# Moving the router of a batch into the next batch's attention, and gathers ahead of scatters

### What does this kernel compute?

```python
h = _layernorm(x) * (1 + ca) + sa
x = x + ga * attention(h)                # 16 heads of 16, causal
h = _layernorm(x) * (1 + cb) + sb
scores = sigmoid(h @ router_weight.T)    # 16 experts in 4 groups
masked = best 2 groups of (scores + router_bias)
_, topk_idx = lax.top_k(masked, 4)
w = scores at topk_idx, divided by their sum, times 2.5
x = x + gb * sum over the 4 experts of w * (silu(h @ gate.T) * (h @ up.T)) @ down.T
```

### What was edited?

Steps 0 to 24 of batch b-1's router leave the tail and stand in twelve small parts between the row maxima of pairs 0 to 2 of batch b; `rank`, `place_tokens` and `tile_table` stand in pair 3. Gathers stand in pairs 0 to 3, scatters in pairs 4 to 6, `table_out` and `rows_table` in pair 6, and the new part's first expert slot in the tail of its first batch. The weighing stands in pairs 6 and 7, two tiles each. There are four gather buffers in place of two. Seven batches are combined within the loop and nine behind it. The last batch's router stands behind all of its tail. The diff, cut to its core, by engine:

```diff
@@ ROUTER_PARTS and the plan
+ROUTER_PARTS = (((0, 1, 2), (3, 4), (5, 6, 7, 8), (9, 10, 11, 12, 13)),
+                ((14,), (15,), (16, 17), (18,)),
+                ((19,), (20,), (21, 22), (23, 24)))
-TAIL_PLACES = (4, 1)
-MORE_PLACES = (7, 3)
-BEGIN_PAIR = 4
-END_PAIR = 3
-SECOND_IN_PAIR = (7, 6)
+TAIL_PLACES = (4, 7)
+MORE_PLACES = (1, 3, 5, 6)
+BEGIN_PLACE = 4
+END_PAIR = 6
+RANK_PAIR = 3
+YG_BUFS = 4
+SCATTERS = {8: (0, 1, 2), 9: (3, 4, 5), 10: (6, 7, 8), 11: (9, 10, 11), 12: (12, 13), 13: (14, 15)}
...
-        pairs = [(b, p) for b in range(first, end) for p in range(PAIRS) if b > first or p > BEGIN_PAIR]
+        pairs = [(b, p) for b in range(first + 1, end) for p in range(PAIRS)]
...
-        wanted += [(b, PAIRS, u) for u in TAIL_PLACES for b in range(first, end)]
-        wanted += [(b, PAIRS, u) for u in MORE_PLACES for b in range(first, end)]
-        wanted += [(b, p, 1) for p in SECOND_IN_PAIR for b in range(first, end)]
+        for u in TAIL_PLACES + MORE_PLACES:
+            wanted += [(b, PAIRS, u) for b in range(first, end) if b > first or u >= BEGIN_PLACE]
...
-        if PART_OF[pending[0]] <= PART_OF[b] - 2:
+        behind = PART_OF[b] - PART_OF[pending[0]]
+        if behind >= 3 or behind == 2 and b > PART_FIRST[PART_OF[b]]:
             combines[b] = pending.pop(0)
...
-        yg = sb("yg", [P, 2, TOP_K, DIM])
+        yg = sb("yg", [P, YG_BUFS, TOP_K, DIM])
@@ sync, batch(b)
-                    if first and p == 1:
-                        fill_pads(k - 1)
-                    if first and p == BEGIN_PAIR:
-                        if k >= 2:
-                            store_rows(FIRST_DUO[k - 1] - 1)
-                        part_begin(k - 1)
-                    if b in COMBINE and p in (4, 5):
-                        load_residual(COMBINE[b], p - 4)
+                    if b in COMBINE and p == 6:
+                        load_residual(COMBINE[b], 0)
+                        load_residual(COMBINE[b], 1)
                     for q in PAIR_SLOTS.get((b, p), []):
                         slot(q)
-                    if b in COMBINE and p >= 6:
-                        store_out(COMBINE[b], p - 6)
-                        load_residual(COMBINE[b], p - 4)
+                    if first and p == 5:
+                        fill_pads(k - 1)
+                    if first and k >= 2 and p == END_PAIR:
+                        store_rows(FIRST_DUO[k - 1] - 1)
                 for u in range(TAIL_SLOTS):
+                    if first and u == BEGIN_PLACE:
+                        part_begin(k - 1)
                     if (b, u) in TAIL_SLOT:
                         slot(TAIL_SLOT[b, u])
-                    if b in COMBINE and u in (2, 4):
-                        store_out(COMBINE[b], 1 + u // 2)
+                    if b in COMBINE and u in (0, 1):
+                        store_out(COMBINE[b], u)
+                        load_residual(COMBINE[b], 2 + u)
+                    if b in COMBINE and u in (4, 6):
+                        store_out(COMBINE[b], u // 2)
@@ tensor, values(b, g, 0)
                     if g == 0:
                         pe.wait_ge(v_ready.sem, v_ready.at(b, TILES))
-                        if b:
-                            pe.wait_ge(placed.sem, placed.at(b - 1, 1))
-                        if b and PART_OF[b] != PART_OF[b - 1]:
-                            pe.wait_ge(table_ready.sem, PART_OF[b])
+                    if g == 1 and b:
+                        pe.wait_ge(placed.sem, placed.at(b - 1, 1))
+                    if g == 2 and b and PART_OF[b] != PART_OF[b - 1]:
+                        pe.wait_ge(table_ready.sem, PART_OF[b])
@@ tensor, attention(b)
                     step(h1, 0)
+                    if p == RANK_PAIR and b:
+                        pe.wait_ge(ot_ready.sem, ot_ready.at(b, 1))
+                        rank(b - 1)
...
-                    if p == 0 and b and PART_OF[b] != PART_OF[b - 1]:
+                    if p == 5 and b and PART_OF[b] != PART_OF[b - 1]:
+                        pe.wait_ge(ot_ready.sem, ot_ready.at(b, 2))
                         table_rows(PART_OF[b - 1])
...
-                    if p == BEGIN_PAIR and b and PART_OF[b] != PART_OF[b - 1]:
-                        part_begin(PART_OF[b - 1])
@@ tensor, tail(b) (scalar: the same move of part_begin)
+                if b and PART_OF[b] != PART_OF[b - 1]:
+                    part_begin(PART_OF[b - 1])
                 tail_unit(8)
...
-                rank(b)
-                if more:
                     fill_s(n, 1, 0)
@@ tensor, after the last batch
+            rank(LAST)
+            pe.wait_ge(placed.sem, placed.at(LAST, 1))
             table_rows(len(PARTS) - 1)
@@ vector, attention(b)
-                    if p == 1 and b and PART_OF[b] != PART_OF[b - 1]:
+                    first = b and PART_OF[b] != PART_OF[b - 1]
+
+                    def router_part(i):
+                        if b and p < len(ROUTER_PARTS):
+                            route(b - 1, *ROUTER_PARTS[p][i])
+
+                    if first and p == 6:
                         table_out(PART_OF[b - 1])
-                    if p == 3 and b and PART_OF[b] != PART_OF[b - 1]:
-                        rows_table(PART_OF[b - 1])
                     if ahead:
                         row_max(b, p + 2, 0)
                     if p + 1 < PAIRS:
                         maxima_in(b, p + 1)
+                    router_part(0)
                     if ahead:
                         row_max(b, p + 2, 1)
                         row_max(b, p + 2, 2)
                     if slots:
                         gate(slots[0])
+                    router_part(1)
                     if ahead:
                         row_max(b, p + 2, 3)
                     if slots:
                         up(slots[0])
+                    router_part(2)
                     if ahead:
                         row_max(b, p + 2, 4)
                         row_max(b, p + 2, 5)
                         maxima(b, p + 2)
-                    if len(slots) == 2:
-                        gate(slots[1])
-                        up(slots[1])
-                    if b in COMBINE and p >= 5:
-                        weigh(COMBINE[b], p - 5)
+                    router_part(3)
+                    if p == RANK_PAIR and b:
+                        place_tokens(b - 1)
+                        if first:
+                            tile_table(PART_OF[b - 1])
                     if b < LAST:
                         if p == 4:
                             norm1(b + 1, True)
-                        if p == 5:
+                        if p == 6:
                             norm1(b + 1, False)
...
+                    if first and p == 6:
+                        rows_table(PART_OF[b - 1])
+                    if b in COMBINE and p >= 6:
+                        weigh(COMBINE[b], 2 * p - 12)
+                        weigh(COMBINE[b], 2 * p - 11)
@@ vector, tail(b)
-                if b in COMBINE:
-                    weigh(COMBINE[b], 3)
...
-                route(b, 0, 1, 2)
                 units(10)
-                route(b, 3, 4, 5, 6, 7, 8, 9, 10)
                 units(11)
-                route(b, 11, 12, 13)
                 units(12)
-                route(b, 14, 15)
                 if more:
                     row_max(n, 0, 0)
-                route(b, 16)
                 units(13)
-                route(b, 17, 18)
                 if more:
                     row_max(n, 0, 1)
-                units(14)
-                route(b, 19, 20, 21)
-                if more:
                     row_max(n, 0, 2)
                     row_max(n, 0, 3)
-                units(15)
-                route(b, 22, 23, 24)
+                units(14)
                 if more:
                     for k in range(4, S_FILLS - 1):
                         row_max(n, 0, k)
                     maxima(n, 0)
-                place_tokens(b)
+                units(15)
...
-                k = PART_OF[b]
-                if b == PART_FIRST[k] + PARTS[k] - 1:
-                    tile_table(k)
@@ vector, after the last batch
+            route(LAST, *range(25))
+            place_tokens(LAST)
+            tile_table(len(PARTS) - 1)
             table_out(len(PARTS) - 1)
@@ gpsimd
-                if n >= 2:
-                    po.wait_ge(out_ready.sem, n - 1)
+                if n >= YG_BUFS:
+                    po.wait_ge(out_ready.sem, n - YG_BUFS + 1)
...
             def attention(b):
-                for p in range(PAIRS):
-                    c = COMBINE.get(b)
-                    if c is not None and p >= 6:
-                        add_stream(c, p - 6)
-                    for i in range(2):
-                        if b and p < TILES:
-                            scatter(b - 1, p, (2 * i, 2 * i + 1))
-                        if c is not None and p >= TILES:
-                            gather(c, p - TILES, (2 * i, 2 * i + 1))
```

(33 more changed lines are left out.)

### Where does the old version spend its time?

How to read it: one execution, slowest core, us unless ns; L and a number is a source line. 1 busy time by engine, 2 the same in 40 slices (tenths; PEclk the granted TensorE clock), 3 DMA queues, 4 the chain that set the end, 5 groups by cost and what they waited for, 6 DMA issues and landing times. The chain is left out here.

```text
span 2491.3 us, 37895 instructions
## 1 busy us (share of the span) xinstructions
PE 2095.4 (84%) x11408; PEld 1314.0 (53%) x11408; DVE 1443.7 (58%) x3602; ACT 996.8 (40%) x2036; POOL 887.1 (36%) x1242
## 2 busy tenths in 40 slices
PE   6988888888899999988898999988998989648840
PEld 4454545454656555555555565554656565436520
DVE  3555556566564646466666656576666666524445
ACT  2333343423445444434344454444454544314420
POOL 1114141414141313225253443535262534343346
PEclk8676767677989898978999898989899999869975
DMA  5010101112131213124233223334232424256655
GB/s 188 1 39 30 39 31 38 38 33 79 42 113 50 95 43 98 56 68 129 77 117 98 93 72 113 91 98 123 79 115 73 130 64 130 72 161 196 189 154 142
DMA packets 172241, 223.89 MB, mean 90 GB/s; under 512 B 21872, under 2 KB 151552, under 8 KB 170512
## 3 DMA queue, kind: packets, MB, share of 16 engines
q1 hardware_dynamic: 147472, 154.33, 19.8%
q0 software_dynamic: 24576, 67.14, 8.7%
HBM read 129.03 MB, written 100.75 MB: 92 GB/s over the span
## 5 line engine op out<-in xcount | busy, mean ns | idle before, releaser
L974 ACT ACTIVATE probs<-ps_t 128x512 f32<-128x512 f32 (+1 forms) x768 | 399.2, 526 | 657.7 <-PE ps_t L577 650.1
L583 PE MATMUL ps_s<-KT,QT 64*128 64x256 f32 (+2 forms) x1024 | 450.1, 483 | 39.9 <-DVE mmax L1219 17.1
L577 PE MATMUL ps_t<-QT,KT 64*128 64x256 f32 (+2 forms) x1024 | 404.3, 444 | 58.6 <-DVE mmax L1219 45.6
L1219 DVE TENSOR_REDUCE mmax<-ps_s 128x1 f32<-128x512 f32 (+1 forms) x512 | 316.4, 620 | 223.3 <-PE ps_s L587 209.4
L1775 POOL DMA_INDIRECT sorted_x<-h_tok,place_u x256 | 253.8, 991 | 362.3 <-DVE place_u L1522 297.8
L635 PE MATMUL ps_m<-w_exp,hT 128*128 x1280 | 354.0, 410 | 12.4 <-issue 10.2
L1752 POOL TENSOR_SCALAR_AFFINE_SELECT probs<-probs 128x384 f32<-128x384 f32 x256 | 135.3, 529 | 546.9 <-ACT probs L974 546.2
L1791 POOL DMA_INDIRECT yg<-sorted_y,row_y x256 | 250.8, 980 | 200.8 <-DVE xc L1281 105.9
L577 PEld LDWEIGHTS ps_t<-QT,KT 64*128 64x128 f32 x1024 | 190.5, 210 | 247.6 <-issue 196.3
L635 PEld LDWEIGHTS ps_m<-w_exp,hT 128*128 128x128 f32 x1280 | 231.2, 200 | 67.5 <-issue 43.9
L583 PEld LDWEIGHTS ps_s<-KT,QT 64*128 64x128 f32 x1024 | 209.3, 227 | 81.7 <-DVE mmax L1219 35.6
(11 more groups left out here) (175 smaller groups left out, 2981.5 us busy)
## 6 DMA issues: line engine op xcount, KB each, us to landing
xs<-sorted_x SPq DMA_DIRECT2D x320, 128.0 KB
sorted_y<-ye SPq DMA_DIRECT2D x160, 256.0 KB
x_in<-x SPq DMA_DIRECT2D x16, 512.0 KB, 4.4
x<-x SPq DMA_DIRECT2D x16, 512.0 KB, 3.9
x_dram<-x SPq DMA_DIRECT2D x16, 512.0 KB, 5.3
sorted_x<-zeros SPq DMA_DIRECT2D x64, 128.0 KB
xc<-x_dram SPq DMA_DIRECT2D x64, 128.0 KB
y<-xc SPq DMA_DIRECT2D x64, 128.0 KB, 2.6
```

The lines of the kernel that those rows point to most:

```text
L577: t_last = mm(t_bank[:, at:at + SEQ - q0], KT[t_rows, t_pair, kt * P:(kt + 1) * P], QT[t_rows, t_pair, q0:SEQ], start=True, stop=True)
L583: mm(s_bank[:, at:at + n], QT[s_rows, p, qt * P:(qt + 1) * P], KT[s_rows, p, 0:n], start=True, stop=False, skip_group_check=True)
L974: nc.scalar.activation(probs[:, h % PROB_BUFS, at:at + n], ps_t[:, f % 2, 0:n], ACT.Exp, scale=SCALE)\
L1219: ins = nc.vector.tensor_reduce(mmax[:, h, qt:qt + 1], ps_s[:, f % 2, 0:(qt + 1) * P], AX_X, ALU.max)
```

### How long did it take before?

| what | value |
| --- | --- |
| median of 3 runs | 2490.45 us (2488.4 to 2493.85) |
| profiled execution, its own time | 2493.37 us |
| its span | 2491.3 us |
| TensorE busy | 2095.4 us (84%) |
| VectorE busy | 1443.7 us (58%) |
| ScalarE busy | 996.8 us (40%) |
| GpSimd busy | 887.1 us (36%) |
| granted TensorE clock, mean | 0.852 |

### What did the forecast say?

The prediction took TensorE to bound the kernel up to the end of the batches. It summed -37 - 15 + 20 = -32 us, with about -5 and +5 us at the end, to 2458 us, range 2415 to 2495 us.

### What happened to the run time?

The edit cost 0.95% of the run time.

The changed kernel took 2514.86 us, the median of four runs (2508.66 to 2517.45), against 2489.46 us for the kernel before, which was run again beside it: 1.0095 times the time before, with a 95% interval of 1.0071 to 1.0119. The change made it about 25 us slower.

What follows compares the result with a forecast made beforehand.

Steps and rivals of the forecast that it cites:

- The tail's waits: Tail: half of TensorE's 74.3 us of waits for row maxima go, as maxima no longer stand behind router steps; -37 us.
- The router in the pairs: Pairs, most of all pair 0: router steps ahead of row maxima can hold a score bank; +1.3 us a batch, +20 us.
- The long wait credited as removed: Pair 3 of a part's first batch: 4.1 us wait behind the expert tables, which move to pair 6 where no maxima are left.
- The clock: Dip after the tail's router stretch gets somewhat shorter; 1 us credited in each of 15 batches, -15 us.
- The end: Behind the batches: four buffers remove the last gathers' stall, about -5 us; four more tiles and the last router cost about +5 us.
- The strongest way to the other side: Pairs 0 to 2: maxima delayed 4 us a batch, clock lower, tail's dip stays; +60 against -37 us, about 2518 us; slower 0.17.

Runs made afterwards that it cites:

- the early gathers: Changed kernel with batch 7's gathers issued by GpSimd ahead of the last batch's scatters: 2504.31 us, ratio 1.0043; with the router also back in the tail: 2458.19 us, 0.9855.

### Why was the prediction wrong?

The change was forecast at 2458 us, faster by 1.3%, and measured at 2514.86 us, slower by 1.0%. The main cause of the outcome is the router's place in the attention: with all of the router put back into the tail and the rest of the change kept, the kernel took 0.9904 of the time before, in place of 1.0095. That is a cost of about 47 us, which outweighs a gain of 24 us by the rest. The step of the prediction that failed is therefore the sum for the router's move, 37 us of waits removed against 20 us added. Compared with the router put back, its place in the attention added 54 us of TensorE's idle time in the pairs and removed 20 us ahead of them, and with it came more time at the lower clock. Within the rest there is a second cost of about 13 us, a wait behind the last batch.

**The tail's waits (forecast: 37 us removed).** The prediction took half of the 74.3 us that TensorE waited for row maxima as removed. From the logits to pair 0, TensorE's idle time fell from 54.5 to 31.5 us over 15 batches, so 23 us were removed there (20 us by the router's place alone: with the router put back into the tail it was 51.9 us). But the waits for row maxima in the whole run rose from 74.8 to 84.1 us. The step failed because a wait was priced where it is removed and not followed to where the same VectorE work was put.

**The router in the pairs (forecast: 20 us added).** This is the term that was mis-sized, and it turned the sign. Against the kernel with the router back in the tail, the changed kernel has 54 us more idle time of TensorE from pair 0 to pair 5 (66.4 against 12.4 us), for 20 us less from the logits to pair 0. In the whole loop that is 34.7 us more idle time. The other 12 us of the 47 us are busy time for the same matmuls (1783.4 against 1771.1 us), more of them at the lower clock: from pair 0 to pair 5 it was at its lower level for 170 us, and for 132 us with the router back in the tail. A second pair of profiled executions, both with the early gathers, gives the same picture: 219.4 against 186.7 us idle, 1803.6 against 1787.4 us busy, 186 against 131 us at the lower level there. The prediction looked at VectorE's free time, nearly 4 us in 10. What counts there is not the sum but the time that a row maximum stands behind other work: TensorE can fill only two score banks ahead, and the current pair's fills stand behind the held fill in its own order. With only the steps of pairs 0 to 2 put back into the tail, and `rank`, placing and tile table left in pair 3, the kernel took 1.0023 of the time before: by that the steps cost 18 us and the block in pair 3 costs 30 us, each give or take 7 to 9 us. In the changed kernel, VectorE does this at the end of pair 3 in batch 12 (start, duration, operation):

```profile
1677.09 0.21 DVE L1245 SCALAR_TENSOR_TENSOR mt<-mmax,mt 128x8 fp32r<-128x8 f32 x1
1677.21 0.16 DVE L1528 TENSOR_TENSOR counts<-counts,ps_o 128x16 f32<-128x16 f32 x1
...
1677.54 0.42 DVE L1532 TENSOR_TENSOR prod<-onehot,slot_e 128x256 f32<-128x256 f32 x1
...
1678.54 0.15 DVE L1558 CAST fill_i<-counts 1x16 int32<-1x16 f32 x1
1678.62 0.16 DVE L1563 TENSOR_TENSOR T<-counts,region 128x16 f32<-128x16 f32 x1
1678.81 0.17 DVE L1564 TENSOR_SCALAR T<-T 128x16 f32<-128x16 f32 x1
1679.02 0.17 DVE L1565 TENSOR_SCALAR T<-T 128x16 f32<-128x16 f32 x1
...
1681.83 0.16 DVE L1581 TENSOR_TENSOR table_f<-tiny 128x1 f32<-128x1 f32 x1
1682.03 0.69 DVE L1229 TENSOR_REDUCE mmax<-ps_s 128x1 f32<-128x512 f32 x1
1682.63 0.68 DVE L1252 TENSOR_TENSOR QT<-ps_s,QT 128x512 fp32r<-128x512 f32 x1
```

and TensorE meanwhile this:

```profile
1675.36 0.38 PE L583 MATMUL ps_t<-QT,KT 64*128 64x256 f32 x1
...
1677.49 0.60 PE L556 MATMUL ps_s<-idn,mt 128*128 128x128 f32 x4
1682.86 0.55 PE L583 MATMUL ps_t<-QT,KT 64*128 64x256 f32 x1 [4.78 <-DVE mmax L1229]
```

The placing takes 1.3 us (1677.21 to 1678.54) and the tile table 3.5 us, and the first row maximum that VectorE takes in pair 4 stands behind both. TensorE is idle for 4.78 us. The clock falls to its lower level inside the gap, and the fill of 64x256 takes 0.55 us where it took 0.38 us before the gap; the windows from 1683 to 1695 us give the clock in the last column but two:

```profile
1683.00:1685.00 2.00, 2.00 (x9) 1.47 (x10) 1.00 (x2) 0.60 (x1) 0.00 (x0) 0.50 0.18 66
1685.00:1690.00 5.00, 5.00 (x29) 1.50 (x31) 1.00 (x3) 1.04 (x3) 2.45 (x4) 0.66 0.07 26
1690.00:1695.00 5.00, 5.00 (x43) 3.30 (x36) 3.08 (x8) 3.64 (x8) 1.98 (x4) 1.00 0.25 89
```

In the kernel before, the tile table stood at the end of the tail.

**The long wait credited as removed.** The prediction was right that the wait of 4.1 us, where `rows_table` stood ahead of pair 3's maxima in a part's first batch, would go by the move to pair 6. It went. But the change put the tile table at the same kind of place, one pair later, and waits of 4.6 to 4.8 us took its turn in the same three batches. The diff showed this, and the prediction did not count it. Moving the tile table alone to the end of pair 5, behind the batch's last row maxima (only the step that adds pair 7's maxima to its queries, `maxima_in`, follows), brought 11 us, give or take 7 (ratio 1.0051).

**The clock (forecast: 15 us gained).** The direction was right, the size stays open, and the reason was wrong. The mean granted clock was 0.860 to 0.865 in the four runs of the changed kernel, and 0.848 to 0.853 in 13 runs of the kernel before, beside which the changed kernel with the early gathers had 0.855 to 0.868 in ten runs. From the logits to pair 0, where the forecast saw the gain, the clock was at its lower level for 249 us before, summed over 15 batches, and for 171 us in the changed kernel, although one window of 10 us still shows a dip to 0.51. But with the router back in the tail it was 182 us, and the mean clock 0.863 to 0.865, so the router's leaving did not bring it. Which of the other moves did was not separated. The size can't be read from one execution: TensorE's busy time in the loop fell from 1802.3 to 1783.4 us, but the kernel with the early gathers, whose loop is the same as the changed kernel's, had 1803.6 us.

**The end (forecast: 5 us gained by four buffers, 5 us lost otherwise).** The four buffers gave nothing: the last gathers took 84.0 us before and after, GpSimd issuing one after the other. The pause of 6.7 us that was read from the chain of waits was a pause of the chain and not of GpSimd, which issued further gathers at 2468.42, 2469.67, 2470.92 and 2472.18 us of that trace. The loss was 17.3 us behind the last logits, of which 14.6 us are one wait: batch 7 is no longer combined within the loop, the last part's `rows_table` waits until its gathers have landed, and these were issued behind the last batch's 16 scatters. With these gathers ahead of the scatters the kernel took 1.0043 of the time before in place of 1.0095, and the time behind the last logits came down from 339.5 to 323.5 us (322.2 us before the change). The prediction counted four more tiles beside the last duos and missed that a wait hangs on them.

**The strongest way to the other side** was put at 2518 us with delayed maxima in pairs 0 to 2, a lower clock inside the attention and the tail's dip unchanged. Its delayed maxima are what happened, and against the router back in the tail the lower clock inside the attention is seen too (170 against 132 us from pair 0 to pair 5; the kernel before had 164 us). But the tail's time at the lower clock fell (249 to 171 us), 23 us of waits went there and not 37, the block in pair 3 was not in it, and the end cost 17 us in place of its 5. That its number comes within 3 us of the measured time is luck.

**Batch 11's logits come 14.6 us earlier than before** (1615.1 against 1629.7 us), which looks like a gain in the loop. By the plan, only 72 duos have been issued there and 76 before, so batches 12 to 15 have four more to do. And in the profiled execution with the early gathers, whose loop is the same, these logits came at 1630.9 us. A comparison of two traces in mid-run must count the work that is done, and one execution of each is too few for 15 us.

What stays open is how the 24 us gained by the rest divide. The trace shows the removed `rows_table` wait (TensorE idle from pair 2 to pair 5: 22.7 us before, 7.0 us with the router back) and the clock; which part the order of gathers and scatters or the plan of duos has was not run.

### What carries over to other kernels?

An engine that is only some 60% busy, as VectorE is in this loop (1195 of 2005 us), can still set the time where its results return a double buffer: ask of each operation that is moved into it what stands right behind it in that engine's order, and not how much free time there is. A serial helper chain belongs where nobody waits for the engine next, and when a chain is moved out of such a place, look whether the same change puts another one in. When a unit of work is deferred past a loop, list every wait that counts it.

### What did the runs show of the hardware?

Short dependent VectorE operations cost far more than their elements. In the tile table, an operation on 16 elements takes 0.16 to 0.17 us and one on 256 elements 0.42 us, and the dependent steps on 16 elements start 0.2 us apart (1678.62, 1678.81, 1679.02 us in the trace). The Trainium skill, page "VectorE: DVE Perf Modes", section on the TRN2 errata, gives (N + 151) cycles at 0.96 GHz for an fp32 tensor_tensor; by that rule an estimate for 16 elements is 0.174 us and for 256 elements 0.424 us, and the trace is close with 0.16 and 0.42 us.

The stretch behind the gap of 4.78 us ran at the lower clock, as the granted clock of 0.50 and the fills of 0.55 in place of 0.38 us show. With the tile table moved to pair 5 this gap is gone, and between the maxima's transposes of pairs 4 and 5 the clock was at its lower level for 27 us in place of 44 us, over 15 batches. The Trainium skill, page "TensorE: Matmul & The Clock Gate", tells in "A second HAM failure mode: psum-queue depth-cycling" of such losses where TensorE idles often and shortly as it cycles through PSUM banks. With the router moved from the tail into the attention, all else the same, this case agrees: from pair 0 to pair 5 idle time rose from 12 to 66 us and the time at the lower level from 132 to 170 us. The sum of idle time alone does not tell the clock, though: against the kernel before, TensorE's idle time in the loop rose from 201.7 to 221.6 us, and the clock's mean rose as well, from 0.852 to 0.864 in the profiled executions.
